# A decoder layer on one core: cross attention in chunks of 512 queries, four weight splits late, ScalarE scales the returned rows, the bias rows read behind two gathers

**Profiler page.** How to read it: one execution, slowest core, us unless ns; L and a number is a source line. 1 busy time by engine, 2 the same in 40 slices (tenths; PEclk the granted TensorE clock), 3 DMA queues, 4 the chain that set the end, 5 groups by cost and what they waited for, 6 DMA issues and landing times.

```text
span 768.2 us, 14211 instructions
## 1 busy us (share of the span) xinstructions
PE 597.9 (78%) x4867; PEld 353.4 (46%) x4867; DVE 453.9 (59%) x870; ACT 389.9 (51%) x860; POOL 212.7 (28%) x330
## 2 busy tenths in 40 slices
PE   3568988998889888889895976888534999999910
PEld 1243433433243343333333765777433777777700
DVE  2566755857355766776233656656775555555558
ACT  1304545655646555564675654646421776766600
POOL 2300004010020000012441443222002576766532
PEclk9867999999999999999999769567855999999965
DMA  6550000006033000001557258343203222222263
GB/s 209 123 125 2 2 1 1 2 1 124 1 73 52 2 1 2 1 2 37 108 125 160 85 177 214 122 139 113 82 29 131 70 91 85 89 86 84 70 232 116
DMA packets 34112, 60.90 MB, mean 79 GB/s; under 512 B 4996, under 2 KB 23853, under 8 KB 33148
## 3 DMA queue, kind: packets, MB, share of 16 engines
q1 hardware_dynamic: 26144, 42.24, 21.6%
q0 software_dynamic: 4320, 11.80, 5.1%
q10 hardware_dynamic: 3580, 5.96, 2.1%
HBM read 43.21 MB, written 16.38 MB: 78 GB/s over the span
## 4 chain that ended last, share of the span: by engine, by line
PE 53%; DVE 20%; DMA 14%; issue 6%; POOL 4%; ACT 2%; ACTq 1%; SPq 0%; DVEq 0%; POOLq 0%
PE ps L1255 9%; PE ps L1294 8%; PE ps L1276 6%; DVE nmx L973 5%; PE ps L1391 5%; DMA XN<-by_token,index 5%; PE ps L1322 3%; DVE nm L973 3%; PE ps L1404 3%; DVE BIGBUF L1147 3%; PE ps L1258 2%; DMA BIGBUF<-in_L_ffn_w_dram 2%; PE ps L1279 2%; DMA BIGBUF<-MT 2%; DMA BIGBUF<-query_parts 2%
## 5 line engine op out<-in xcount | busy, mean ns | idle before, releaser
L758 ACT ACTIVATE ARENA<-ps 128x512 f32<-128x512 f32 (+1 forms) x264 | 151.6, 598 | 98.7 <-PE ps L1276 50.3
L973 DVE TENSOR_REDUCE nmx<-ps 128x2 f32<-128x1024 f32 (+3 forms) x108 | 126.2, 1182 | 70.3 <-PE ps L1258 35.5
L1255 PE MATMUL ps<-BIGBUF 96*128 96x512 bf16 (+3 forms) x384 | 104.7, 346 | 26.9 <-DVE nmx L973 8.2
L973 DVE TENSOR_REDUCE nm<-ps 128x12 f32<-128x924 f32 (+4 forms) x76 | 74.0, 987 | 67.6 <-PE ps L1255 34.6
L1276 PE MATMUL ps<-BIGBUF 99*128 99x512 bf16 x288 | 105.0, 393 | 0.3 <-ACT ARENA L758 0.3
L628 POOL CAST MP<-nm 128x16 bf16<-128x16 f32 x32 | 12.7, 398 | 276.2 <-DVE scratch L982 151.8
L1294 PE MATMUL ps<-ARENA,XN 128*32 128x512 f32 x432 | 78.8, 617 | 0.5 <-ACT ARENA L758 0.2
L1255 PEld LDWEIGHTS ps<-BIGBUF 96*128 96x128 bf16 x384 | 37.1, 103 | 82.0 <-DVE nmx L973 21.5
L1391 PE MATMUL ps<-XN,BIGBUF 128*128 128x128 f16 x1080 | 69.8, 223 | 3.5 <-issue 1.9
L1391 PEld LDWEIGHTS ps<-XN,BIGBUF 128*128 x1080 | 65.6, 100 | 6.0 <-issue 3.1
L643 POOL DMA_INDIRECT by_choice<-XN,dest x45 | 52.5, 1167 | 36.5 <-DVE XN L1120 36.2
(11 more groups left out here) (219 smaller groups left out, 1083.0 us busy)
## 6 DMA issues: line engine op xcount, KB each, us to landing
BIGBUF<-in_L_ffn_w_dram SPq DMA_DIRECT2D x14, 512.0 KB, 5.2
query_parts<-BIGBUF SPq DMA_DIRECT2D x16, 384.0 KB, 2.5
BIGBUF<-query_parts SPq DMA_DIRECT2D x8, 768.0 KB, 7.8
XN<-in_L_ffn_w_dram SPq DMA_DIRECT2D x12, 512.0 KB, 5.3
BIGBUF<-query_parts SPq DMA_DIRECT2D x8, 512.0 KB, 10.0
X<-in_x_dram SPq DMA_DIRECT2D x4, 512.0 KB, 5.4
BIGBUF<-query_parts SPq DMA_DIRECT2D x8, 256.0 KB, 11.6
by_token<-XN ACTq DMA_DIRECT2D x4, 512.0 KB, 2.9
```

The source lines that it names most:

```text
L758: nc.scalar.activation(PRING[q % RING][0:rows], bank(q % RING_AT)[0:rows], ACT.Exp, scale=SCALE).then_inc(p_ready, 1)
L973: ins = nc.vector.tensor_reduce(dst.rearrange("p (a h) -> p a h", a=width), ps[:, ring_home[o]:ring_home[o] + width, 0:nh * ns].rearrange( ...
L1255: ins = mm(o_[:, a * ns:(a + 1) * ns], QT[0:KQ, c, h, col:col + P], keys, start=a == 0, stop=not diag and a == nh - 1, skip_group_check=True)
```

**Old kernel.**

| | us |
|---|---|
| median of three runs (lowest, highest) | 763.79 (761.27, 765.95) |
| profiled execution, its span | 770.21, 768.2 |
| TensorE matmul busy | 597.9 (78%) |
| VectorE busy | 453.9 (59%) |
| ScalarE busy | 389.9 (51%) |
| GpSimd busy | 212.7 (28%) |
| chain that ended last | PE 53%, DVE 20%, DMA 14%, issue 6% |

**Computes.**

```python
x = x + attn(layernorm(x))        # latent 128, 16 heads of 16, causal, T = 1024, one shared key and value head
x = x + xattn(layernorm(x), ctx)  # 16 heads of 16, the context has S = 77 rows per batch, bias on qkv and on the output
x = x + ffn(layernorm(x))         # 14 experts, top 2 by a softmax gate, w1 256x512, exact gelu, w2 512x256, then
                                  # clip(h + w_0 * out_0 + w_1 * out_1, -100, 100), h the normalised rows
```

**Patch.** Cross attention: a head now stands for four tiles of one batch. A score matmul has one head's keys as weights and 512 queries as columns, in place of 128, and a value matmul likewise. The exponentials stay 64 of 77 x 512. The four tiles of a chunk wait for the maxima of all four, and none of their tails begins before the chunk's last fold. The folded rows have six buffers in place of two.

The weight rounds come in another order, with two of them (four splits) at the end: those of the last round are made by VectorE behind the routing's arithmetic, and the first gather waits for them as for all splits. `b2` is read after the first two gathers instead of beside them. At the end ScalarE multiplies the returned rows with their weights, VectorE adds and clips; GpSimd adds nothing any more.

```diff
-    ROUNDS = ((8, 0), (11, 0), (10, 1), (0, 0), (1, 1), (12, 0), (13, 1), (2, 0), (3, 1), (4, 0), (5, 1), (6, 0), (7, 1), (9, 2))
+    ROUNDS = ((8, 0), (10, 1), (0, 0), (1, 1), (12, 0), (13, 1), (2, 0), (3, 1), (4, 0), (5, 1), (6, 0), (7, 1), (9, 2), (11, 1))
...
-            return t % NT + 1 if kind == "S" else 1
+            return t % NT + 1 if kind == "S" else HG
...
+                turn += 0.0 if n < N else 0.4 * (3 - n % 4)
...
+                if n < N:
+                    put += [(z + 1.05, ("yf", n, 0))]
+                else:
+                    put += [(begin[n] + 2 * (n % 4 + 1) + 1.05, ("yf", n, 0))]
+                    z += 0.9 * (n % 4)
...
+            for a in range(2):
+                sp.wait_ge(xg_loaded[a], 16)
             sp.dma_start(b2all[:], ...).then_inc(b2_loaded, 16)
...
-                        pe.wait_ge(mrows[n % 4], 16 * (n // 4 + 1))
+                        for a in range(n % 4, n % 4 + 1 if what == "S" else 4):
+                            pe.wait_ge(mrows[a], 16 * (n // 4 + 1))
...
-                        for a in range(HG):
-                            h = k * HG + a
-                            ins = mm(o_[0:S, a * P:(a + 1) * P], KT2[0:KM, b, h, 0:S], QT[0:KM, c, h, col:col + P],
-                                     start=a == 0, stop=a == HG - 1, skip_group_check=True)
+                        h = (k % G) * HG + k // G
+                        ins = mm(o_[0:S, :], KT2[0:KM, b, h, 0:S], QT[0:KM, c, h, :], start=True, stop=True)
...
-                        for a in range(HG):
-                            for g in range(G):
-                                ins = mm(bank(PV_BANK)[32 * g:32 * g + 32, a * P:(a + 1) * P], V2X[:, b, g * HG + a, :],
-                                         PRING[(q + g) % RING][0:S, a * P:(a + 1) * P], start=a == 0, stop=a == HG - 1,
-                                         skip_group_check=True)
+                        for g in range(G):
+                            ins = mm(bank(PV_BANK)[32 * g:32 * g + 32, :], V2X[:, b, g * HG + k, :], PRING[(q + g) % RING][0:S],
+                                     start=True, stop=True)
...
-            low_parts(E - 1, 0)
+            low_parts(E - 2, 0)
             dve.wait_ge(ranked, 1)
...
-            low_parts(E - 1, 1)
+            low_parts(E - 2, 1)
             dve.wait_ge(inverted, 1)
...
+            low_parts(E - 1, 0)
+            low_parts(E - 1, 1)
             dve.wait_ge(te_ready, 1)
             turn(0, 0)
...
+                for n in range(N)[slice(g * (N // GROUPS), (g + 1) * (N // GROUPS))]:
+                    for k in range(2):
+                        ins = nc.scalar.activation(RET[:, k, n, :], RET[:, k, n, :], ACT.Copy, scale=wts[:, n, k:k + 1])
+                ins.then_inc(weighted, 1)
...
-                for k, into in ((0, XN3), (1, FINAL)):
-                    for n in range(N)[group]:
-                        ins = nc.vector.scalar_tensor_tensor(out=FINAL[:, n, :], in0=RET[:, k, n, :], scalar=wts[:, n, k:k + 1],
-                                                             in1=into[:, n, :], op0=ALU.mult, op1=ALU.add)
-                    link(ins)
+                link(nc.vector.tensor_tensor(FINAL[:, group, :], RET[:, 0, group, :], RET[:, 1, group, :], ALU.add))
+                link(nc.vector.tensor_tensor(FINAL[:, group, :], FINAL[:, group, :], XN3[:, group, :], ALU.add))
+                link(nc.vector.tensor_scalar(FINAL[:, group, :], FINAL[:, group, :], 100.0, -100.0, ALU.min, ALU.max))
+                nc.vector.tensor_tensor(FINAL[:, group, :], FINAL[:, group, :], X[:, group, :], ALU.add).then_inc(fin_ready, 1)
```

More of the change, by code:

```diff
@@ L46, in decoder_layer @@
     assert LAT == P and WPE == FC * D and KQ <= 96 and HG * P == 512 and S <= SP
-    ROUNDS = ((8, 0), (11, 0), (10, 1), (0, 0), (1, 1), (12, 0), (13, 1), (2, 0), (3, 1), (4, 0), (5, 1), (6, 0), (7, 1), (9, 2))
-    ROUND_AT = ((0.3, 3.0), (4.7, 7.4), (6.7, 9.3), (9.0, 11.5), (11.0, 13.5), (13.2, 15.7), (15.2, 17.6), (17.3, 19.8),
-                (19.3, 21.8), (21.4, 24.3), (23.4, 26.2))
+    ROUNDS = ((8, 0), (10, 1), (0, 0), (1, 1), (12, 0), (13, 1), (2, 0), (3, 1), (4, 0), (5, 1), (6, 0), (7, 1), (9, 2), (11, 1))
+    ROUND_AT = ((0.3, 3.2), (6.9, 9.8), (8.2, 12.0), (11.5, 14.2), (14.2, 17.0), (16.2, 19.0), (18.9, 21.5), (21.0, 23.3),
+                (23.4, 25.6), (25.2, 27.6))
     assert len(ROUNDS) == E
@@ L102, in decoder_layer @@
         bkv = place([2 * D])[0:1]
+        taken[0] = 11 * 2 * WPE
         wqkvup = place([D + 2 * HD])
@@ L120, in decoder_layer @@
         PRING = [PR[:, a, u, :] for a in range(3) for u in range(2)] + [STG[:, u * 512:(u + 1) * 512] for u in range(2)]
-        YF = STG[:, 2 * 512:4 * 512].rearrange("p (a t) -> p a t", a=2)
+        YFS = ([STG[:, u * 512:(u + 1) * 512] for u in range(2, 4)] +
+               [BIGBUF[:, 11 * 2 * WPE + u * 512:11 * 2 * WPE + (u + 1) * 512] for u in range(4)])
         STAGES = [BIGBUF[:, 9 * 2 * WPE:10 * 2 * WPE], XN[:].rearrange("p n d -> p (n d)"), STG[:]]
@@ L169, in decoder_layer @@
         YT = sb("YT", [P, 2, C, P])
-        scratch = sb("scratch", [P, 1])
+        scratch = sb("scratch", [P, 4])
         scratch_act = sb("scratch_act", [P, 2])
@@ L269, in decoder_layer @@
         GROUPS = N // 2
-        BY_POOL = GROUPS - 2
-        b2_loaded, x3_stored = sem("b2_loaded"), sem("x3_stored")
+        b2_loaded, x3_stored, wts_ready = sem("b2_loaded"), sem("x3_stored"), sem("wts_ready")
         ranked, slot_ready, te_ready = sem("ranked"), sem("slot_ready"), sem("te_ready")
@@ L278, in decoder_layer @@
         returned = [sem("returned_%d" % g) for g in range(GROUPS)]
-        dest_ready, clipped = sem("dest_ready"), sem("clipped")
-        fin_ready, fin_pool = sem("fin_ready"), sem("fin_pool")
+        dest_ready, fin_ready, weighted = sem("dest_ready"), sem("fin_ready"), sem("weighted")
         credited = [q for group in (e,) for name, q in group.items()]
@@ L291, in decoder_layer @@
         number = {item: n for n, item in enumerate(items)}
+        heads = [*range(N), *range(N, 2 * N, 4)]
+        last_self, last_cross = N - 1, 2 * N - 4
         def where(n):
@@ L324, in use, with folded, fold_of @@
             return sum(1 for _, a in ROUNDS[:n] if a == ROUNDS[n][1])
+        def folded(m):
+            return YFS[m % 2 if m < N else (m - N) % len(YFS)]
+        def fold_of(n, a):
+            return n if n < N else n // 4 * 4 + a
         RING_KINDS = ("max", "mt", "xt", "lt", "q", "kv", "kt", "cx", "kv2", "k2t", "rx", "rl")
@@ L332, in schedule @@
         def schedule():
-            flat = [(n, p) for n in range(2 * N) for p in range(2 * quads(n))]
+            flat = [(n, p) for n in heads for p in range(2 * quads(n))]
             begin = {n: q for q, (n, p) in enumerate(flat) if p == 0}
             done = {n: q + 1 for q, (n, p) in enumerate(flat)}
+            for n in range(N, 2 * N):
+                begin[n], done[n] = begin[n // 4 * 4], done[n // 4 * 4]
             put = [(q + 0.25 + 0.5 * u, ("st", n, 2 * p + u)) for q, (n, p) in enumerate(flat) for u in range(2)]
@@ L351, in schedule @@
                 z = done[n]
-                put += [(z + 1.05, ("yf", n, 0)), (z + 2.0, ("ytr", n, 0)), (z + 2.3, ("yn", n, 0)), (z + 3.0, ("yt", n, 0)),
+                if n < N:
[3 more added lines that the diff above has]
+                    z += 0.9 * (n % 4)
+                put += [(z + 2.0, ("ytr", n, 0)), (z + 2.3, ("yn", n, 0)), (z + 3.0, ("yt", n, 0)),
                         (z + 4.0, ("proj", n, 0)), (z + 4.3, ("add", n, 0)), (z + 5.2, ("stat", n, 0))]
@@ L367, in schedule @@
                     f = 0.6 if m == 2 * NC - 1 else 1.0
-                    q = min(need[(kind, c)] - (20 if f == 1.0 else 12), limit)
+                    q = min(need[(kind, c)] - (20 if f == 1.0 else 10), limit)
                     assert q >= ready, (m, q, ready)
@@ L378, in schedule @@
                 put += [(done[number[("X", 4 * n + 3)]] + d, o) for d, o in (
-                    (5.5, ("pow", n + 2 * NC, 0)), (5.8, ("xn3", n, 0)), (6.2, ("rx", n, 0)), (6.6, ("rx", n, 1)),
-                    (6.7, ("xd", n, 0)), (7.3, ("rl", n, 0)), (7.35, ("lg", n, 0)), (7.5, ("ex", n, 0)))]
+                    (8.2, ("pow", n + 2 * NC, 0)), (8.5, ("xn3", n, 0)), (8.9, ("rx", n, 0)), (9.3, ("rx", n, 1)),
+                    (9.4, ("xd", n, 0)), (10.0, ("rl", n, 0)), (10.05, ("lg", n, 0)), (10.2, ("ex", n, 0)))]
             z = done[number[("S", N - 1)]]
@@ L386, in schedule @@
             end = done[number[("X", N - 1)]]
[L387 to L391, removed]
+            put += [(z + 27.4, ("load", E - 4, 0)), (z + 29.4, ("load", E - 3, 0)), (end + 6.0, ("load", E - 2, 0)),
+                    (end + 8.6, ("load", E - 1, 0)),
+                    (end + 0.5, ("high", E - 4, 0)), (end + 1.6, ("high", E - 4, 1)), (end + 2.5, ("high", E - 3, 0)),
```

(59 more changed lines are left out.)

**Estimate beforehand.** The prediction took TensorE as most often, but not alone, on the cross attention's chain of waits. Its terms, -14 + 4 + 2 - 2.5, gave about -11 us: 753 us, between 739 and 767.

**Effect.** New time over old: 1.0202, so slower.

The changed kernel takes 779.41 us (773.88 to 781.72), the kernel before beside it 764.20 us: a ratio of 1.0202, interval 1.0156 to 1.0247, so about 15 us slower.

A forecast was written before the change was run, and what follows sets the result against it.

The forecast's parts named there:

- The matmuls: Cross attention: wider score and value matmuls free some 13 and 15 us of TensorE, about 14 us of it on the chain.
- one of 512 should take about half: Cross attention scores: four matmuls of 128 columns take 0.43 us, one of 512 about half; 64 units give some 13 us.
- The wait for the rows of maxima: Cross attention: a wait holding TensorE for 13.26 us, which the change does not take away.
- one for expert weights: Cross attention: a wait holding TensorE for 14.75 us, which the change does not take away.
- The bunched tails: After the last cross attention chunk four tiles fold, turn and project in a row instead of one: about 4 us more.
- The routing: Two more splits ahead of the first gather start it some 5 us later; with its sooner landing, a loss of about 2 us.
- the bias rows out of the way: Routing: without the bias rows beside it the first gather lands perhaps 3 us sooner.
- The end: Returned rows: a group takes 2.6 us instead of 3.17; eight save 4 us, less 1.5 for ScalarE's first group: 2.5 us.
- The forecast's own way to a slower kernel: Transfers and ScalarE's order set cross attention, TensorE's gain becomes waiting, tails and late gather cost fully: 769 us; slower by over 1%: 0.11.

**Why the prediction was wrong.**

The forecast was 753 us, 11 us faster; the kernel became 15 us slower, 779.4 against 764.2 us.

**Main cause.** The chunks of 512 queries cost 11.7 us, by the order that they force and not by their matmuls: with the cross attention alone put back to 128 queries the ratio to the kernel before fell from 1.020 to 1.005, and with the chunks' order kept and only their matmuls cut back to 128 columns the kernel took 779.5 us, against 779.4 (ratios 1.0237 and 1.0202, intervals that overlap). The late splits with the bias rows and the new order of the loads cost 5.9 us more (1.0048 with them and ScalarE's weighting, 0.9971 with the weighting alone), and the weighting gave 2.2 us back.

**The matmuls, forecast to give 28 us of TensorE time and 14 us on the chain: they gave nothing.** The step that failed was "one of 512 should take about half" of four of 128. It took half of the 0.43 us of four narrow matmuls for a cost that widening removes; the row was taken where the granted clock was 0.50, and 512 columns at 1.2 GHz are 0.43 us. The changed kernel's wide one takes 0.43 us at a granted clock of 0.50, too, and 0.22 us at 2.4 GHz, where four narrow ones take 0.23. The values agree: 1.87 us wide and 1.86 us narrow at the lower clock, 0.99 and 1.01 at the higher. The weight loads that fell away had run beside other matmuls: four of the narrow scores' loads, 117 ns each in the median, would not fit into 0.23 us one after another. The Trainium skill, page "TensorE: Matmul & The Clock Gate", section "Back-to-back issue gap", gives N/2.4 + 2.5 ns at the full clock and N/1.2 ns at half of it for an isolated matmul of N columns; the 0.22 and 0.43 us of these traces agree. The same section of the Trainium skill states some 81 ns for each matmul of 128 columns in a sustained stream with weight loads; the narrow scores, four in 0.23 us, do not show that, and the measurement decides.

**The wait for the rows of maxima, forecast to stay as it is: it grew in effect.** The forecast said that this wait holds TensorE for 13.3 us and one for expert weights for 14.8 us, before and after. Both figures are transfers from issue to landing: in the kernel before TensorE stood 5.5 us at the rows, and ScalarE 6.3 us at those weights. In the changed kernel the transfer of the rows is shorter, 11 us, and TensorE stands 9.3 us. In the kernel put back to 128 queries the first two tiles go ahead of this wait, with scores from 404.7 us on; a joint chunk needs the rows of all four tiles, those of the third and fourth stood behind a 1.5 MB read on the sync queue, and the first score came at 420.3 us. Making a late start in the kernel with all chunks at 128, by the order of the sync queue alone (first score at 415.2 us), cost 7.5 us. Taking it away in the changed kernel gave only some 3.5 us, within the intervals: ScalarE, whose queue keeps its order, then stood 7.1 us at the first weights, issued right behind that read. So in the order of 128 queries the start is shown to be worth several us; in the order of the chunks that is not shown, since a second wait lies right behind it.

**The bunched tails, forecast at 4 us: about 9 us by the traces.** From the last value matmul to the last router logits the changed kernel needs 27.5 us, the one put back to 128 queries 18.3 us; in all four profiled kernels with chunks throughout it is 27.5 to 28.8 us, in all five with single tiles 17.9 to 18.5. This is read, not proved by a time: with the last chunk alone at 128 the stretch shrank to 21.5 us, yet the kernel took 785.5 us, since its last value matmul came 12 us later. The change also sets a chunk's router steps further behind its end in the list (the logits 10.0 places in place of 7.3), and no run separates that from the bunching.

**The routing, forecast at a loss of 2 us: 5.9 us with all that goes with it.** The wait of the gather for two late splits was seen and sized nearly right: 5 us forecast, 6.6 us from the index to the gather in the trace. What was counted against it, 3 us for the bias rows out of the way, was given back two gathers later: the first lands in 2.9 us in place of 5.6, but the third, now beside the bias rows, takes 7.0 us, where in the kernel before it was in use 4.2 us after its issue. No run puts the bias rows back alone. With the cross attention at 128 queries and the splits moved to a buffer that the gathers do not wait for, the ratio fell from 1.0048 to 0.9987, 4.7 us. In the changed kernel the same edit gave 1.1 us, which its interval cannot tell from nothing, though its gather, too, started 0.5 us behind the index.

**The end, forecast at -2.5 us: -2.2 us.** With ScalarE's weighting alone the kernel before took 759.9 us, a ratio of 0.9971 (0.9947 to 0.9995); VectorE's 2.5 us for a group of rows in place of 3.1 (the forecast had 2.6 and 3.17) fit it.

**The forecast's own way to a slower kernel**, 769 us with the cross attention set by the transfers and by ScalarE's order, named waits that the traces show. Its 769 us had no term for the late start, the tails at 4 us, and a gain of TensorE that only turned into waiting; there was no gain to turn.

What stays open is how the 11.7 us divide. By its exponentials the changed kernel begins the first chunk 15.8 us later than the one put back to 128 queries, but the third only 1.3 us later (473.8 against 472.5 us); then the third chunk takes 37.4 us to the next one's first exponential in place of 27.5, and TensorE is granted less there. The rows are 20 us windows (length, busy time of PE, PEld, DVE, ACT and POOL, granted clock, DMA share, GB/s), of the changed kernel, of the one put back to 128 queries and of the kernel before:

```profile
480.00:500.00 20.00, 18.16 (x111) 13.62 (x109) 12.34 (x25) 9.06 (x18) 4.10 (x11) 0.59 0.22 80
...
480.00:500.00 20.00, 16.86 (x214) 14.47 (x215) 15.08 (x34) 15.16 (x28) 6.69 (x13) 0.91 0.53 175
...
480.00:500.00 20.00, 17.05 (x191) 14.11 (x189) 12.59 (x24) 13.34 (x23) 5.70 (x11) 0.61 0.39 120
```

The kernel before, too, took 36.3 us for its third chunk, at 0.61, so this stretch is not the chunks' alone; no run separates the clock from the order that brings it about. The kernels with one or two chunks put back were no faster than the changed one, so the cost is not a sum of a start and an end that can be taken away one by one.

**What to carry to other kernels.**

Before counting a gain from wider matmuls, divide a narrow one's time by its columns at the granted clock of that stretch: four of 128 columns in 0.43 us at 1.2 GHz or 0.23 at 2.4 have nothing left to save. A larger unit of work needs all its inputs at once; look which transfer the last of them stands behind, and what of the smaller units ran ahead of that wait. Where several queues keep their order, price a removed wait by a run, since the next queue may stand at the transfer behind it (TensorE's 9.3 us at the rows became ScalarE's 7.1 us at the weights). A piece of the chain that is a transfer lasts from issue to landing; read beside it how long the engine itself stood (13.3 us of transfer, 5.5 us of TensorE).

**What the runs showed of the hardware that was not expected.**

- Sixteen float32 value matmuls of 128 columns in four column groups (32 records) took 1.01 us and the same columns in four matmuls of 512 (8 records) took 0.99 us at a granted clock of 1.00: the weight loads of the narrow ones, 106 to 110 ns each, added no more than the 0.02 us.
- Two executions of the same cross attention differed by 8.7 us from first score to last value matmul (138.0 and 129.3 us), with granted clocks of 0.61 and 0.76 from 480 to 500 us: a single profile of such a stage is uncertain by more than most of the parts that were to be weighed.
